# A gated delta-rule attention kernel on eight cores: products in 32-token blocks, norms folded into the step size, softplus, another order of steps

## The chip, the cores and the metric

One Trainium2 chip, all 8 cores, one program. A core has five engines with their own queues: PE (TensorE), DVE (VectorE), ACT (ScalarE), POOL (GpSimd) and SP (SyncE, which issues the DMAs here). Each queue runs in order; steps on different engines are tied together by semaphores. The metric is the device time in microseconds of the slowest core. Each core computes the output of 128 tokens (two sequences of 512 tokens, four cores each), but runs the recurrence over all 512 tokens that lie before and in its part (padded with zeros in front), so the cores do the same work and exchange nothing.

## What is computed

```
x  = hidden (2, 512, 256);  xn = layernorm(x)
q, k, v = silu(conv4(xn @ Wq)), silu(conv4(xn @ Wk)), silu(conv4(xn @ Wv))   # 16 heads of 128
g    = -exp(A_log) * softplus(xn @ Wfa @ Wfb + dt_bias)
beta = sigmoid(xn @ Wb)
q, k = l2norm(q) * 128**-0.5, l2norm(k)
for t:  S = S * exp(g_t)                       # per head, S is 128 x 128
        u = (v_t - k_t S) * beta_t;  S = S + k_t u;  o_t = q_t S
o = rmsnorm(o) * o_norm_w * sigmoid(xn @ Wga @ Wgb);  s = o @ Wo
f = top-8-of-64 experts(xn) + shared expert(xn);  out = x + s * silu(f)
```

Everything is float32.

## The kernel before

The 16 heads are the units u of a software pipeline. The recurrence of a head is done in four chunks of 128 tokens. Inside a chunk the triangular system is built and inverted by doubling: `level(u, l)` for l = 0 to 6 multiplies keys by queries whose distance lies in a block pair of size s = 2^l; between levels `keys(u, l)` on POOL and `queries(u, l)` on DVE multiply half of the keys and queries by decay products (`total`, POOL), so that no exponent overflows. `keep` (DVE, a masked copy) takes what is valid out of PSUM into `Bt` and `Pt`. The inverse grows level by level: `inv_w` (PE), `copy_w` (ACT), `inv_t` (PE), `inverse` (DVE, a masked copy into `Tt`), `turn_t` (DVE, a transpose by 32 x 32 blocks). Then follow the serial steps of the four chunks: `solve` (PE), `copy_u` (ACT), `grow` (PE), `state` (DVE), `old` (PE), `right` (DVE), and for the last chunk `read_out` and the gated norm (`out_square` to `out_project`).

In `level`, keys and queries of levels 0 to 4 are whole chunks: level 0 is one product of elementwise pairs (POOL, `pair`) with a matrix of ones, level 1 uses folded copies (`fold`, `fold_copy`), levels 2 to 4 load 128 x 128 weights and stream 64 columns of which the mask keeps the blocks on the diagonal. Results are 256 columns wide. Only levels 5 and 6 and the inverse use tiles of the array. The norms of q and k are sums over partitions: squares on POOL, products with 128 x 128 ones on PE (`norm_k`, `norm_q`), Ln and Exp over all 512 and 128 columns on ACT, and multiplications on DVE (`unit_k`, `unit_q`); `beta_k` (POOL) multiplies by beta, which a DMA spreads over the partitions. The softplus is put together from Abs, Relu, Exp, Ln, Square and a polynomial for small values (ACT and DVE, names ending in `_z`), because exp and ln share one table set. ScalarE loads a table set three times in each cycle: silu, sigmoid, and back to exp and ln.

Each engine has a loop over i = 0 to 19, whose body is a list of steps `run(step, i - lag, ...)` written out by hand; that list is the order on the engine, and one pass through it is called a cycle here. Every cycle advances all heads by one stage: projections of head i, levels of head i - 2, serial steps of head i - 3. The same holds on all engines, so in the steady state one cycle is the time for one head.

## Time and profile before

| | before |
|---|---|
| median of 3 runs | 522.66 us (522.16 to 527.22) |
| profiled execution, its own time | 522.99 us |
| span of its slowest core (core 1) | 521.2 us (cores: 512.2 to 521.2) |
| PE busy, share of the span | 458.0 us, 88% |
| DVE | 417.4 us, 80% |
| ACT | 307.3 us, 59% |
| POOL | 231.6 us, 44% |
| DMA, mean of the core's 16 engines | 20.6% on the main queue |
| TensorE clock granted, mean | 0.939 of full speed |

A busy PE is a PE with a matmul in flight; since the ends of matmuls are modelled and overlap the next ones, the distance from one start to the next tells what a step occupies in the queue. The trace of the slowest core is read below.

### The profile page before, as it was taken

Reading aid. Unit: us, or ns where it says so; the run is one execution under the profiler, and the core shown is the slowest. Engines: PE = TensorE matmul, PEld = TensorE weight load, DVE = VectorE, ACT = ScalarE, POOL = GpSimd, SP = SyncE. Lnnn points to the kernel's source line nnn. Section 1 sums busy time; section 2 is a strip of 40 time slices with the busy share of each in tenths; the row PEclk is TensorE's granted clock in tenths of the full one; section 3 lists DMA queues with packets and bytes.
Section 4 is the critical chain, followed back from the end, with each engine's and each line's share of the span. In section 5 each row is a group of like instructions: output and inputs, shape, how many; then the busy total and the mean of one; then the engine's idle time right before and its main releaser. Section 6 shows DMA issues by size and latency. Waiting matters only on the chain.

```text
span 521.2 us, 16410 instructions; the slowest of 8 cores (512.2 to 521.2 us)
## 1 busy us (share of the span) xinstructions
PE 458.0 (88%) x6103; PEld 330.5 (63%) x6103; DVE 417.4 (80%) x1002; ACT 307.3 (59%) x626; POOL 231.6 (44%) x382
## 2 busy tenths in 40 slices
PE   0686598999999999999999999999999999989964
PEld 0442375867676776767676858585858676767742
DVE  2463679489898989898989898989898998978721
ACT  2157364565858584858585757666675859563122
POOL 4202436155454636364545363736454554636300
PEclk9998888599999999999999999999999999986975
DMA  7302950300403040404040302122120401000000
GB/s 217 121 0 67 225 180 2 96 29 1 134 2 134 2 134 2 135 1 134 3 134 3 119 16 88 48 66 70 33 103 9 148 22 31 3 13 1 13 1 10
DMA packets 17309, 33.26 MB, mean 64 GB/s; under 512 B 1472, under 2 KB 8640, under 8 KB 17104
## 3 DMA queue, kind: packets, MB, share of 16 engines
q1 hardware_dynamic: 17232, 32.22, 20.6%
q8 instruction: 50, 0.82, 0.6%
q14 instruction: 27, 0.22, 0.1%
HBM read 32.02 MB, written 0.20 MB: 62 GB/s over the span
## 4 chain that ended last, share of the span: by engine, by line
PE 45%; DVE 29%; issue 14%; ACT 5%; DMA 3%; SPq 2%; DVEq 1%; POOL 0%; ACTq 0%; POOLq 0%
PE FB L579 7%; PE LV L409 6%; DVE KpQ L779 4%; PE FB L332 3%; PE LV L398 3%; DVE act_v L729 3%; PE ACC L587 2%; PE CHB L533 2%; PE IA L452 2%; DVE Bt L789 2%; PE IA L481 2%; PE FB L343 2%; DVE lz L707 2%; DVE kn L746 2%; DVE hz L695 2%
## 5 line engine op out<-in xcount | busy, mean ns | idle before, releaser
L1248 POOL TENSOR_TENSOR Ks<-Ks,tot 128x256 f32<-128x256 f32 x96 | 68.2, 711 | 181.6 <-PE LV L409 124.1
L1117 ACT ACTIVATE W<-IA 128x256 f32<-128x256 f32 x80 | 30.5, 382 | 90.6 <-PE IA L452 61.3
L789 DVE COPY_PREDICATED Bt<-mask,LV 128x256 f32<-128x256 uint32 x80 | 34.4, 429 | 34.9 <-PE LV L409 34.0
L409 PE MATMUL LV<-KpQ,Ks 128*128 128x64 f32 (+1 forms) x384 | 55.0, 288 | 0.0
L409 PEld LDWEIGHTS LV<-KpQ,Ks 128*128 128x128 f32 x384 | 49.2, 200 | 1.1
L779 DVE TENSOR_TENSOR KpQ<-KpQ,tot 128x320 f32<-128x320 f32 x96 | 47.9, 499 | 0.0
L579 PE MATMUL FB<-xT,gu 128*128 128x128 f32 x256 | 39.0, 301 | 2.8 <-DMA gu<-wgu 2.8
L579 PEld LDWEIGHTS FB<-xT,gu 128*128 128x128 f32 x256 | 34.5, 210 | 5.6 <-DMA gu<-wgu 4.3
L332 PE MATMUL FB<-xT,wpc 128*128 128x512 f32 x64 | 37.0, 666 | 0.0
L817 DVE COPY_PREDICATED Tt<-mask,IA 128x256 f32<-128x256 uint32 x80 | 34.6, 432 | 2.5 <-PE IA L481 1.3
L729 DVE SCALAR_TENSOR_TENSOR act_v<-FB,wpc,act_v 128x511 f32<-128x511 f32 (+2 forms) x48 | 35.3, 736 | 1.1 <-ACT act_v L1048 1.0
L721 DVE SCALAR_TENSOR_TENSOR act_k<-FB,wpc,act_k 128x511 f32<-128x511 f32 (+2 forms) x48 | 35.3, 736 | 0.2 <-ACT act_k L1043 0.2
L1235 POOL TENSOR_TENSOR tot<-tot 128x160 f32<-128x160 f32 (+2 forms) x96 | 33.8, 352 | 2.5
L1225 POOL TENSOR_TENSOR Ks<-kn,bb 128x512 f32<-128x512 f32 x16 | 22.2, 1389 | 28.3 <-DVE kn L746 20.0
L323 PE MATMUL FB<-xT,wpc 128*128 128x512 f32 x64 | 34.4, 628 | 0.0
L846 DVE STREAM_TRANSPOSE T<-Tt 128x512 f32<-128x512 f32 x48 | 33.9, 705 | 0.6
L546 PEld LDWEIGHTS CHB<-U,ksT 128*128 128x128 f32 x96 | 16.6, 203 | 26.1 <-ACT U L1133 22.5
L546 PE MATMUL CHB<-U,ksT 128*128 128x128 f32 x96 | 21.4, 307 | 9.0 <-ACT U L1133 8.9
L1133 ACT ACTIVATE U<-CHB 128x128 f32<-128x128 f32 x64 | 17.5, 274 | 20.0 <-PE CHB L533 19.2
L516 PEld LDWEIGHTS CHB<-S,KpQ 128*128 128x128 f32 x96 | 16.7, 203 | 16.9 <-DVE S L865 15.2
L760 DVE SCALAR_TENSOR_TENSOR KpQ<-kn,E 128x512 f32<-128x512 f32 x16 | 27.0, 1687 | 0.0
L796 DVE COPY_PREDICATED Pt<-mask,LV 128x64 f32<-128x64 uint32 x112 | 26.4, 236 | 0.1
(178 smaller groups left out, 1197.2 us busy)
## 6 DMA issues: line engine op xcount, KB each, us to landing
wpc<-wproj SPq DMA_DIRECT2D x16, 518.0 KB, 3.6
gu<-wgu SPq DMA_DIRECT2D x16, 512.0 KB, 6.2
dw<-wdown SPq DMA_DIRECT2D x16, 256.0 KB, 4.0
bb<-beta_rows SPq DMA_DIRECT2D x16, 256.0 KB, 5.3
wbc<-route_rows SPq DMA_DIRECT2D x2, 1024.0 KB, 12.7
wo<-wout SPq DMA_DIRECT2D x16, 128.0 KB, 6.1
mask<-masks SPq DMA_DIRECT2D x1, 1120.0 KB, 11.6
xw<-x SPq DMA_DIRECT2D x1, 512.0 KB, 6.9
```

The source lines that it names most:

```text
L323: m = mm(FB[1][:, :], weight(u, 2 + k), xT[:, k, :], start=k == 0, stop=k == KT - 1)
L332: m = mm(FB[2][:, :], weight(u, 4 + k), xT[:, k, :], start=k == 0, stop=k == KT - 1)
L409: m = mm(to, chunk(Ks(u), c), q, start=True, stop=True)
L546: mm(ch_s, chunk(ksT(u), c), U(2 * u + c % 2), start=True, stop=True).then_inc(done[f"grow{c}"], 1)
L579: m = mm(FB[0][:, (g * PPU + a) * TAIL:(g * PPU + a + 1) * TAIL], gu[:, u % 2, a, k, g, :], xT[:, k, T0:SEQ], start=k == 0, stop=k == KT - 1)
L721: stt(act_k(u)[:, j:SEQ], FB[1][:, 0:SEQ - j], tap_of(u, 1, TAPS - 1 - j), act_k(u)[:, j:SEQ], ALU.mult, ALU.add).then_inc(done[f"conv_k{j ...
L729: stt(act_v(u)[:, j:SEQ], FB[2][:, 0:SEQ - j], tap_of(u, 2, TAPS - 1 - j), act_v(u)[:, j:SEQ], ALU.mult, ALU.add).then_inc(done[f"conv_v{j ...
L779: tt(q, q, by.to_broadcast([P, (EXT - lo) // (2 * s), s]), ALU.mult).then_inc(done[f"queries{l}"], 1)
L789: ve.copy_predicated(second(Bt(u, l), s), split(mask[:, l, 0:SEQ // 2].bitcast(U32), s), split(bank[:, 0:SEQ // 2], s))
L817: ve.copy_predicated(second(Tt(u), s), split(mask[:, l, 0:SEQ // 2].bitcast(U32), s), split(src, s))\
L846: t = ve.transpose(T(u), Tt(u))
L1248: tt(k, k, by.to_broadcast([P, hi // (2 * s), s]), ALU.mult).then_inc(done[f"keys{l}"], 1)
```

## The change

The function computed stays the same. The parts:

- **Compact blocks.** Levels 0 to 4 are products of 32-token blocks: `level` loads 32 columns of keys (a 128 x 32 tile of the array, at one of four column groups) and streams 16 columns of queries, 32 for the last chunk, 16 products for a level (level 0 has 4 more for the diagonal). Results are 64 columns wide instead of 256, so `keep_b`, `inverse` and `turn_t` work on 64 or 128 columns. `pair`, `fold` and `fold_copy` go. The inverse gets a level 1 on PE (`inv_w1`, `inv_t1`) and `inv_x`/`copy_x` in the place of `turn_half`/`copy_half`. At the end `quads` (four small copies, ACT) puts the blocks into the full matrix `Tf`.
- **Norms in the step size.** k and q stay unnormalized; `norms` is 20 products of 128 x 32 squares with one column of ones, which give one number for each token on its own partition. beta / |k|^2 multiplies the small results (`keep_b`, `copy_u`), |k| multiplies v (`copy_v`, `right`), and |q| goes into the epsilon of the output norm. Eleven operations on 1 to 5 columns (DVE) and four on ACT replace the wide ones. `norm_k`, `norm_q`, `unit_k`, `unit_q`, `beta_k`, `square_k`, `square_q`, `load_beta` go.
- **Softplus.** ACT's Softplus function replaces the six passes of ACT and three of DVE; the output gate is exp(-softplus(-x)).
- **Output.** The output of the last chunk has tokens on partitions, so that its norm is a sum along a row (`out_square` with an accumulator); a transpose (`turn_o`, `copy_o`) goes ahead of `out_project`.
- **Order.** Every engine has a new list; the loops run to 21, a head is in flight for more than four cycles of PE.

The diff, cut to its core:

```diff
-            def norm_q(u):
-                after(pe, "square_q", u)
-                after(pe, "conv_k3", u)
-                mm(FB[1][:, 0:TAIL], ones, sq_q(u), start=True, stop=True).then_inc(done["norm_q"], 1)
+            def norms(u):
+                after(pe, "square", u)
+                after(pe, f"keep_p{SMALL_LEV}", u - 1)
+                after(pe, f"keep_b{SMALL_LEV}", u - 1)
+                for c in range(NX):
+                    for b in range(NB):
+                        m = mm(norm_bank[block_of(b), c:c + 1], chunk(sq(u), c)[:, block_of(b)], ones,
+                               start=True, stop=True)
+                m.then_inc(done["norms"], 1)
...
-                    mm(bank[:, 0:HEXT + TAIL], ones, pairs(u), start=True, stop=True).then_inc(done["level0"], 1)
-                    return
...
-                        mm(bank[:, c * HALF:(c + 1) * HALF], chunk(Kf(u), c), Qf(u)[:, c * HALF:(c + 1) * HALF],
-                           start=True, stop=True)
-                    mm(split(bank[:, SEQ // 2:HEXT], s), Ks(u)[:, T0:SEQ], second(KpQ(u)[:, SEQ:EXT], s),
-                       start=True, stop=True).then_inc(done["level1"], 1)
-                    return
...
+                    for c in range(NC):
+                        n = 1 if c < NC - 1 else 2
+                        at = c * HT
+                        for b in range(NB):
+                            m = mm(packed(bank[block_of(b), at:at + n * HT], n, s), k[:, c, b, :],
+                                   seconds(q[:, c:c + n, b, :], s), start=True, stop=True)
+                    if l == 0:
+                        for b in range(NB):
+                            m = mm(diag_bank[block_of(b), :], k[:, NC - 1, b, :], k[:, NC, b, :],
+                                   start=True, stop=True)
+                m.then_inc(done[f"level{l}"], 1)
...
-                stt(KpQ(u)[:, 0:SEQ], kn(u), -1.0, E(u)[:, 0:SEQ], ALU.mult, ALU.mult).then_inc(done["decay_k"], 1)
-                tt(KpQ(u)[:, SEQ:EXT], qn(u), E(u)[:, T0:SEQ], ALU.mult).then_inc(done["decay_q"], 1)
+                tt(KpQ(u), kq(u), E(u), ALU.mult).then_inc(done["decay"], 1)
...
+                ve.reciprocal(step_c(u), norm_eps(u)[:, 0:NC]).then_inc(done["recip_n"], 1)
+                tt(step_c(u), step_c(u), beta[:, :, u], ALU.mult).then_inc(done["scale_n"], 1)
...
-                    ve.copy_predicated(second(Bt(u, l), s), split(mask[:, l, 0:SEQ // 2].bitcast(U32), s),
-                                       split(bank[:, 0:SEQ // 2], s))
...
+                    stt(split(B0[:, :], HT), split(bank[:, 0:NC * HT], HT), -1.0,
+                        step_c(u).to_broadcast([P, NC, HT]), ALU.mult, ALU.mult).then_inc(done["keep_b0"], 1)
+                after(ve, f"inv_w{l}", u - 1)
+                if l < SMALL_LEV:
+                    src = packed(src, NC, s)
+                    by = step_c(u).to_broadcast([P, NC, HT // s, s])
+                tt(to, src, by, ALU.mult).then_inc(done[f"keep_b{l}"], 1)
...
-                ve.copy_predicated(second(Tt(u), s), split(mask[:, l, 0:SEQ // 2].bitcast(U32), s), split(src, s))\
+                    ve.copy_predicated(seconds(TP(u)[:, 0:NC, :], s),
+                                       packed(mask[:, l, :, :].rearrange("p c t -> p (c t)").bitcast(U32), NC, s),
+                                       packed(src, NC, s)).then_inc(done[f"inv{l}"], 1)
...
-                tt(kf[:, :, 0], k[:, :, 1], below[:, :, 0], ALU.mult).then_inc(done["fold_mul0"], 1)
-                tt(qf[:, :, 1], q[:, :, 2], below[:, :, 1], ALU.mult).then_inc(done["fold_mul1"], 1)
-                tt(kf[:, :, 0], kf[:, :, 0], k[:, :, 0], ALU.add)
-                tt(qf[:, :, 1], qf[:, :, 1], q[:, :, 3], ALU.add).then_inc(done["fold"], 1)
...
-                    t = ve.transpose(T(u), Tt(u))
-                else:
-                    t = ve.transpose(first(T(u), TILE), first(Tt(u), TILE))
+                    ve.transpose(Tr[:, :, :].rearrange("p c t -> p (c t)"),
+                                 TP(u)[:, 0:NC, :].rearrange("p c t -> p (c t)")).then_inc(done[f"turn_t{l}"], 1)
...
-                tt(R(2 * u + c % 2), chunk(vT(u), c), ch_r, ALU.add).then_inc(done[f"right{c}"], 1)
+                stt(R(2 * u + c % 2), chunk(vT(u), c), key_len(u)[:, c:c + 1], ch_r, ALU.mult, ALU.subtract)\
...
-                A(relz(u), FB[0][:, :], ACT.Relu, bias=exp_a_dt[:, u:u + 1], scale=exp_a[:, u:u + 1])\
-            def exp_z(u):
-                A(ez(u), ez(u), ACT.Exp, scale=-1.0).then_inc(done["exp_z"], 1)
-                A(lz(u), ez(u), ACT.Ln, bias=one).then_inc(done["log_z"], 1)
-                A(hz(u), ez(u), ACT.Square, bias=poly_bias, scale=3.0 ** -0.5).then_inc(done["square_z"], 1)
-                A(small(u), ez(u), ACT.Relu, scale=-1.0, bias=small_bound).then_inc(done["small_z"], 1)
+            def plus_z(u):
+                table(SOFTPLUS)
+                after(ac, "project_z", u)
+                after(ac, "exp_e", u - 2)
+                after(ac, "tail_e", u - 2)
+                A(lz(u), FB[0][:, :], ACT.Softplus, bias=dt_bias[:, u:u + 1]).then_inc(done["plus_z"], 1)
...
+                table(SOFTPLUS)
...
+                table(LOGEXP)
+                A(gate(u), gate(u), ACT.Exp, scale=-1.0).then_inc(done["gate_exp"], 1)
...
+                table(LOGEXP)
+                A(E(u)[:, 0:SEQ], lz(u), ACT.Exp, scale=neg_exp_a[:, u:u + 1]).then_inc(done["exp_e"], 1)
+                A(E(u)[:, SEQ:EXT], lz(u)[:, T0:SEQ], ACT.Exp, scale=neg_exp_a[:, u:u + 1]).then_inc(done["tail_e"], 1)
...
+                table(SILU)
+                A(kq(u), kq(u), ACT.Silu).then_inc(done["silu_kq"], 1)
...
+                A(sq(u), kq(u), ACT.Square).then_inc(done["square"], 1)
...
+                table(SILU)
...
-                ac.preload_act_table_set(LOGEXP)
...
-                A(first(W(u), s), split(bank_w, s), ACT.Copy).then_inc(done[f"copy_w{l}"], 1)
+                    A(firsts(Ws[:, :, :], s), packed(bank_w[:, 0:NC * HT], NC, s), ACT.Copy, scale=-1.0)\
...
+                A(T64[snd, :, 0:TILE], bank_w[snd, CH:2 * CH].rearrange("p (c t) -> p c t", c=NC), ACT.Copy)\
...
+                for b in range(NB):
+                    m = A(Tf(u)[block_of(b), :, block_of(b)], TP(u)[block_of(b), :, :], ACT.Copy)
...
-                A(U(2 * u + c % 2), ch_u, ACT.Copy).then_inc(done[f"copy_u{c}"], 1)
+                A(U(2 * u + c % 2), ch_u, ACT.Copy, scale=step_c(u)[:, c:c + 1]).then_inc(done[f"copy_u{c}"], 1)
...
+                table(LOGEXP)
+                after(ac, "eps_n", u)
+                A(key_len(u), norm_eps(u)[:, 0:NC], ACT.Ln).then_inc(done["log_n"], 1)
...
+                after(ac, "out_var", u)
+                A(out_len(u), out_var(u), ACT.Ln).then_inc(done["out_log"], 1)
...
-                A(orn[:, :], orn[:, :], ACT.Exp, scale=-0.5).then_inc(done["out_rsqrt"], 1)
+                A(out_len(u), out_len(u), ACT.Exp, scale=-0.5).then_inc(done["out_rms"], 1)
...
-                tt(sq_k(u), act_k(u), act_k(u), ALU.mult).then_inc(done["square_k"], 1)
-                tt(sq_q(u), act_q(u), act_q(u), ALU.mult).then_inc(done["square_q"], 1)
-                tt(Ks(u), kn(u), bb[:, u % 2, :], ALU.mult).then_inc(done["beta_k"], 1)
...
-                tt(split(pairs(u)[:, 0:SEQ // 2], 1), q[:, 0:SEQ // 2, :], k, ALU.mult)
-                tt(split(pairs(u)[:, SEQ // 2:HEXT], 1), q[:, SEQ // 2:HEXT, :], first(tail, 1), ALU.mult)
-                tt(pairs(u)[:, HEXT:HEXT + TAIL], qn(u), tail, ALU.mult).then_inc(done["pair"], 1)
-                gp.tensor_copy(split(Kf(u), 4)[:, :, 1], split(Ks(u), 4)[:, :, 1])
-                gp.tensor_copy(split(Qf(u), 2)[:, :, 0], split(KpQ(u)[:, 0:SEQ], 4)[:, :, 2]).then_inc(done["fold_copy"], 1)
...
+                gp.tensor_copy(TP(u)[:, 0:NC, :], ident32s).then_inc(done["fresh"], 1)
```

Three places of the order. First PE, from the last but one serial step to the product of level 0; names are tile of PSUM, operands, shape. Before:

```order
L533 MATMUL CHB<-R,Tt 128x128
L393 MATMUL LV<-pairs,const_sb 128x448
L502 MATMUL FB<-const_sb,Ks 128x128 x3
L481 MATMUL IA<-Tt,W 32x32 x8
L556 MATMUL CHB<-KpQ,S 128x128
L557 MATMUL CHB<-Pt,U 128x128
L491 MATMUL FB<-const_sb,act_v 128x128 x4
L398 MATMUL LV<-Qf,Kf 128x64 x4
L400 MATMUL LV<-KpQ,Ks 128x64
```

and after the change (L435 and L439 are level 0, L396 the norms):

```order
L538 MATMUL CHB<-R,Tf 128x128
L377 MATMUL FB<-xT,wpc 128x512
L516 MATMUL FB<-const_sb,kq 128x128 x3
L548 MATMUL CHB<-U,ksT 128x128
L435 MATMUL LV<-KpQ,kq 32x16 x12
L435 MATMUL LV<-KpQ,kq 32x32 x4
L439 MATMUL LV<-kq 32x32 x4
L396 MATMUL LV<-const_sb,sq 32x1 x20
```

The product of 448 columns (L393), the folded level 1 (L398, L400), the half transposes (L423) and, elsewhere in the cycle, the two wide norm products have gone; level 0 and the norms are 40 products of 128 x 32 weights.

Second PE, at the first step of the inverse. Before, from the inverse at level 2 (L447, L476) around level 3 (L409):

```order
L447 MATMUL IA<-T,Bt 32x16 x16
L533 MATMUL CHB<-vT,Tt 128x128
L409 MATMUL LV<-KpQ,Ks 128x64 x3
L409 MATMUL LV<-KpQ,Ks 128x128
L546 MATMUL CHB<-U,ksT 128x128
L476 MATMUL IA<-Tt,W 32x16 x16
```

and after the change, the inverse at level 1 (L467, L491) around level 3 (L435):

```order
L538 MATMUL CHB<-vT,Tf 128x128
L467 MATMUL IA<-Tr,Bs 32x16 x16
L435 MATMUL LV<-KpQ,kq 32x16 x12
L435 MATMUL LV<-KpQ,kq 32x32 x4
L491 MATMUL IA<-TP,Ws 32x16 x16
L548 MATMUL CHB<-U,ksT 128x128
L386 MATMUL FB<-xT,wpc 128x131 x2
L387 MATMUL FB<-wpc,ga 128x128
L527 MATMUL CHB<-S,KpQ 128x128
```

A level in the place of L409 now has 16 products instead of four, with a quarter of the weights' columns, and stands between `inv_w` and `inv_t` of the level below as before.

Third ACT, where table sets are loaded. Before, all three loads of a cycle stand around the silu steps:

```order
L1117 ACTIVATE W<-IA 128x64x4
L1133 ACTIVATE U<-CHB 128x128
L1069 ACT_TABLE_LOAD
L1069 ACTIVATE sg<-FB 128x256
L1071 ACTIVATE act_k<-act_k 128x512
L1073 ACTIVATE act_q<-act_q 128x128
L1075 ACTIVATE act_v<-act_v 128x512
L1083 ACT_TABLE_LOAD
L1083 ACTIVATE gate<-gate 128x128
L1084 ACT_TABLE_LOAD
```

After the change there are five in a cycle; here are two of them, between the copies of the inverse (Ws, L1148) and of the chunks (U, L1189):

```order
L1148 ACTIVATE Ws<-IA 128x32x2
L1189 ACTIVATE U<-CHB,scal 128x128
L1058 ACT_TABLE_LOAD
L1090 ACTIVATE E<-lz,neg_exp_a 128x512
L1091 ACTIVATE E<-lz,neg_exp_a 128x128
L1148 ACTIVATE Ws<-IA 128x16x4
L1106 ACTIVATE kq<-FB,wpc 128x128
L1189 ACTIVATE U<-CHB,scal 128x128
L1058 ACT_TABLE_LOAD
L1074 ACTIVATE gate<-FB 128x128
L1148 ACTIVATE Ws<-IA 128x8x8
L1058 ACT_TABLE_LOAD
```

Each of the six copies of the inverse in a cycle now has other steps in front of it, and five of the six have a table load between them and the copy before.

## Rows read from the trace of the kernel before

**Rows 1.** Stretches: length, busy us (instructions) of PE, PEld, DVE, ACT, POOL; clock, DMA.
```profile
81.00:109.00 28.00, 26.41 (x241) 20.73 (x239) 18.87 (x41) 13.23 (x25) 11.01 (x19) 0.70 0.17 58
...
272.80:300.10 27.30, 26.12 (x379) 19.07 (x379) 25.15 (x62) 18.60 (x39) 14.02 (x24) 1.00 0.19 66
...
468.00:495.00 27.00, 26.20 (x457) 20.49 (x457) 20.69 (x56) 7.70 (x20) 12.91 (x24) 0.82 0.02 7
```

**Rows 2.** Single lines L316, L393, L568: ns min/median/max, first and last start (us).
```profile
L316 PE MATMUL FB<-fa,wpc x32: 592/644/1190, 27.0 to 441.0; 128*128 128x512 f32 x32
...
L393 PE MATMUL LV<-pairs,const_sb x32: 539/542/954, 53.6 to 475.7; 128*128 128x448 f32 x32
...
L568 PE MATMUL ACC<-wo,osc x32: 379/382/797, 128.8 to 516.5; 128*128 128x256 f32 x32
```

**Rows 3.** Chain that ended last, one cycle: start us, us on the chain, what.
```profile
258.36 1.10 PE LV L398 x8
259.47 0.22 PE LV L400 x2
259.69 0.34 PE FB L423 x4
...
260.90 0.22 PE CHB L563 x2
...
262.62 1.09 PE LV L409 x8
...
266.62 0.89 PE LV L409 x8
```

**Rows 4.** PE in order of time, one cycle: start us, us, line, tile, shape, count.
```profile
249.39 1.12 PE L316 MATMUL FB<-fa,wpc 128*128 128x512 f32 x2
...
255.11 0.92 PE L393 MATMUL LV<-pairs,const_sb 128*128 128x448 f32 x2
255.86 0.49 PE L502 MATMUL FB<-const_sb,Ks 128*128 128x128 f32 x3
...
274.53 1.02 PE L352 MATMUL FB<-sq_k,const_sb 128*128 128x512 f32 x2
275.49 0.50 PE L412 MATMUL LV<-KpQ,Ks 128*32 128x32 f32 x16
275.91 0.49 PE L533 MATMUL CHB<-R,Tt 128*128 128x128 f32 x2
276.33 0.44 PE L447 MATMUL IA<-T,Bt 32*32 32x16 f32 x32
276.70 1.12 PE L316 MATMUL FB<-fa,wpc 128*128 128x512 f32 x2
```

**Rows 5.** Groups by line and form, DVE: busy us, mean ns, idle before.
```profile
L760 DVE SCALAR_TENSOR_TENSOR KpQ<-kn,E 128x512 f32<-128x512 f32 x16 | 27.0, 1687 | 0.0
...
L707 DVE COPY_PREDICATED lz<-small,hz 128x512 f32<-128x512 uint32 x16 | 12.1, 757 | 0.6
...
L746 DVE TENSOR_TENSOR kn<-act_k,rn_k 128x512 f32<-128x512 f32 x16 | 10.9, 679 | 0.1
...
L779 DVE TENSOR_TENSOR KpQ<-KpQ,tot 128x320 f32<-128x320 f32 x80 | 41.3, 516 | 0.0
```

**Rows 6.** The same view, ACT.
```profile
L1084 ACT ACT_TABLE_LOAD x16 | 20.5, 1283 | 0.3
...
L1019 ACT ACTIVATE lz<-ez,const_sb 128x512 f32<-128x512 f32 x16 | 11.4, 710 | 0.0
```

**Rows 7.** DVE and POOL in order of time: start us, us, line, what.
```profile
282.13 0.84 POOL L1248 TENSOR_TENSOR Ks<-Ks,E 128x256 f32<-128x256 f32 x1
282.17 1.16 DVE L779 TENSOR_TENSOR KpQ<-KpQ,E 128x320 f32<-128x320 f32 x1
```

**Rows 8.** Chain that ended last, late stretch at half clock: start us, us, what.
```profile
466.74 1.71 PE FB L352 x2
...
471.13 0.55 PE IA L476 x32
```

1212 lines of the change are left out of this document (620 added, 592 removed).

## Prediction

> **What bounds the kernel now.** I read the stretches first. From 109 us to 440 us every stretch of one cycle looks like the one shown in [rows 1]: of 27.30 us PE has a matmul in flight for 26.12, DVE is busy 25.15, ACT 18.60, POOL 14.02, and the clock is full. So in the steady state PE's queue sets the pace, with DVE close behind: in its order PE has 1.2 us per cycle in which nothing runs. The first product of each head (L316) confirms the length of a cycle: 249.39 to 276.70 us, 27.31 us [rows 4]. From its first start at 27.0 to its last at 441.0 us [rows 2] lie 15 cycles, 414.0 us, 4.5 us more than 15 x 27.3; that is the start, where clock and loads are worse. After 441.0 us follow 34.7 us to the last level 0 (L393, 475.7 us) and 45.5 us from there to the end of the span. The profiled execution took 522.99 us, 1.8 us more than its span of 521.2 us, and stands within 0.1% of the median 522.66 us. So I need three things: the cycle P after the change, what start and end add, and 1.8 us.
>
> **PE, the sum of its queue.** I take what a step occupies from one start to the next, or its time on the chain. What goes: the folded level 1, 1.10 + 0.22; the half transposes, 0.34; the norm product of the output, 0.22 (L563); levels 2 to 4, 1.09 + 0.89 and a third like the second, 2.87 [rows 3]; level 0, 255.11 to 255.86, 0.75; the norm product of k, 274.53 to 275.49, 0.96 [rows 4]; that of q, one 128-column product, taken as 0.22 like L563. Sum 6.7 us.
>
> What comes: the nearest row for a product of 128 x 32 weights is L412 at level 5, 16 records (two for each fp32 product) in 275.49 to 275.91, 0.42 us, for 640 streamed columns. A new level 1 to 4 has twice the records (32), but also 640 columns. The row for 32 records is L447 with 32 x 32 tiles, 276.33 to 276.70, 0.37 us, 512 columns [rows 4]. The two rows agree if streamed columns, not records, set the time, so I take 0.44 us for a level, 4 x 0.44 = 1.76. The other bound is 26 ns for each record, as in L412: 0.84 us. Level 0 has 896 columns, 0.59 (bound 1.05). The norms are 40 records of one column, 0.46 at L447's rate (bound 1.05). `inv_w1` and `inv_t1` are 2 x 0.37, `inv_x` 0.2, `turn_o` 0.22. Sum 4.0 us; with the bounds 6.5. The lower bound is that a level costs what L447's 32 records do, 0.37: 3.6 us.
>
> PE's queue then holds 26.1 - 6.7 + 4.0 = 23.4 us (23.0 to 25.9).
>
> The Trainium skill, TensorEngine Tiling (Array Packing), Instruction Overhead, speaks against this: each matmul costs about 60 cycles, so that one with a free dimension of 1 is no cheaper than one of 60. By that, an estimate, the 208 new records of levels 0 to 4 and norms would take 25 ns each, 5.2 us in place of 2.8, and the sum would be 25.8. The trace disagrees for 32 x 32 tiles (11.6 ns a record, L447, [rows 4]); for 128 x 32 weights with 16 columns no row here decides.
>
> **DVE.** It loses the two multiplications of k and its decay, 1.69 + 0.68, for one of 640 columns, 0.8 at the rate of L746; three passes of the softplus like L707, 2.3; the folding and the small unit and output products, some 2.5; and the masked copies and transposes of 256 and 512 columns become 64 and 128 (some 3). It gains eleven operations on a few columns, about 0.15 to 0.2 each, 1.9. From 25.15 that leaves 17 to 18 us. One thing works against it. When DVE and POOL both multiply in SBUF they slow each other: L779 takes 1.16 us instead of its 0.52 beside POOL's L1248 [rows 5, 7], and L760 1.69 where L746 with as many columns takes 0.68 [rows 5]. After the change `queries(l+1)` and `keys(l+1)` wait for the same level and start together, six times a cycle; at 0.6 us each DVE comes to 21 us. It is still below PE.
>
> **ACT.** Five table loads of 1.28 us in place of three, +2.6 [rows 6]. Five of the six passes of 512 columns for the softplus go, 5 x 0.71 = 3.6 [rows 6], and the wide Ln and Exp of the norms (about 2). `square`, `quads`, `tail_e`, `copy_x`, `copy_o` and the small Ln and Exp add 3.5 to 4. So ACT stays at 19 to 20 us. POOL loses squares, beta, pairs and fold copies and falls to 9 or 10. Both are covered by PE's 23.4.
>
> **Waits inside the cycle.** I laid the new lists of the four engines beside each other, with these durations. Most dependencies have room, as the list puts a level between `inv_w` and `inv_t`, and projections between the inverse steps. Three places are late. Level 1 comes on PE only 0.8 us after level 0 (behind norms and `inv_w5`), while `queries1` and `keys1` need 1.16 us for each other's company [rows 7] and some 0.3 for the ends: 0.6 us of wait. `inv_t6` waits for `copy_w6`, which stands on ACT behind `out_log`, which waits for DVE's `out_variance`, which waits for `out_square`: 0.3. `inv_t3` waits for `copy_w3` behind `gate_plus` and its table load: 0.3. With small ones, 1.4 us, about what the cycle has now (1.2). What is queued behind each is all of PE's list, so they add in full. P = 23.4 + 1.4 = 24.8 us.
>
> **Start and end.** The chain to the first projection is as before: L316's successor starts at 27.5 (estimate, from 27.0). Between the first and second head PE's list has half its steps missing, but head 0's chain to level 1 stands ahead of head 1's `project_z`; I take 17 to 18 us, and 2 more than a cycle for the next: together 15P - 5 from first to last `project_z` (bounds -8 and +4.5, what it is now). The last `project_z` to the last level 0 is 0.84 of a cycle by its place in the list. From there 45 us, now 45.5: one more step of the inverse (+1.5), no folding, smaller masks (-2). Sum: 27.5 + 15P - 5 + 0.84P + 45 + 1.8 = 69.3 + 15.84P. At P = 24.8 that is **462 us**.
>
> **Rivals.**
> - *Small matmuls are charged by the record.* With 26 ns for each (L412's rate, [rows 4]) PE's queue is 25.9 us and P 27.3 with the same waits, though some waits then vanish: P = 26.5 to 27.3, 489 to 502 us. By the page's 25 ns it would be P = 27.2, 500 us. For it: no row has 128 x 32 weights with 16 columns; against it: L447.
> - *Waits between the engines, not PE's sum, set the cycle.* If the company of POOL and DVE delays each of the four `queries` and `inverse` steps that precede `inv_w2` to `inv_w5` by 0.4 us more, or a table load is late in front of each copy of the inverse, P = 26.4 and the time 487 us. For it: DVE is 92% busy now and still makes PE wait only 1.2 us, so order can hide much; against: five loads stand where three stood. By the Trainium skill, ScalarE: Activation LUTs, What ACT_TABLE_LOAD costs, each switch has a drain of about 1.38 us besides its 1.28; by that estimate ACT would come to 26 us and be the bound, at P = 27 or more, 497 us. The trace disagrees: 0.3 us of idle time ahead of 16 loads [rows 6].
> - *Fewer waits.* P = 23.4 with no waits at all, or cheap norms: 436 to 445 us.
> - *Slower: the clock.* A half clock takes L352 from 0.96 to 1.71 us and L476 from 0.37 (as L447) to 0.55 [rows 4, 8]. In the steady state it is full now, but in the stretch from 81 to 109 us it was at 0.70 although PE was busy for 26.41 of 28 us [rows 1]. The new list has some 3 us with nothing but small tiles around level 0, norms, `inv_w5`, level 1 and `inv_t5`, with a wait in it. The time is that of before at P = 28.6. That takes 3.8 us more in each cycle, at 0.8 us per us of full-clock work about 5 of PE's 23.4 us at half clock in every cycle. At 8 us of it: P = 31, 560 us.
> - *No gain*, P near 28.3 to 28.9 by any of these together, within 1%.
>
> **How the numbers follow.** Forecast (446 to 478 us) 0.50; the two rivals with P of 26 to 27.5 (478 to 505) 0.27; fewer waits (under 446) 0.13; 505 to 517 us 0.03; within 1% 0.02; slower 0.05. A difference under 1% could not be told from none. Faster by over 1% is thus 0.93. The 8 in 10 range leaves out the lower half of the fast case and the upper part of the rivals: 438 to 498 us.
>
> **What would show it.** After: the distance between the starts of `project_z` (P) near 24.8; a level of 16 products occupies 0.44 us from start to start and the norms under 0.5; PE busy for over 90% of the cycle; DVE near 20, ACT near 19.5, POOL near 9.5 us in it; PE's largest waits at level 1 (for `keys1` or `queries1`), `inv_t6` and `inv_t3` (for the copies on ACT); clock at 1.0 from about 110 us; the last level 0 near 45 us before the end. It is wrong if a level occupies 0.8 us, if PE is busy below 85% and waits for ACT, or if the clock shows 0.5 in the steady state.

## The result and the profile after

| | before | after |
|---|---|---|
| median of the 8-core time, us | 522.79 (20 runs, 519.22 to 527.22) | 527.5 (20 runs, 524.91 to 531.68) |
| ratio to before | 1 | 1.0092, 95% interval 1.0072 to 1.0112 |
| profiled execution, us (span) | 522.99 (521.2, core 1) | 530.45 (528.5, core 3) |

The changed kernel is 0.9% slower than the one before, where 462 us had been forecast and the range ended at 498. Medians are over all executions; ratios, here and below, compare only those in the chip's faster state with such runs of the kernel before made beside them, so they differ a little from the quotient of the medians.

The page of the changed kernel, its engines, granted clock, queue 8 and the start of the chain that ended last:

```profile
span 528.5 us, 23963 instructions; the slowest of 8 cores (508.2 to 528.5 us)
PE 432.8 (82%) x9875; PEld 319.3 (60%) x9875; DVE 310.8 (59%) x1097; ACT 317.5 (60%) x692; POOL 146.2 (28%) x267
...
PEclk9986689997998989798989899897989798975555
...
q8 instruction: 80, 1.31, 1.0%
...
PE 67%; issue 12%; ACT 8%; DMA 4%; DVE 4%; POOL 3%; SPq 1%; ACTq 0%; DVEq 0%
```

DVE fell to 59% and PE to 82% of the span, so no engine is full; the clock digits go between 7 and 9 all through the steady state; and 12% of the last chain is "issue", time in which PE waited for nothing that the profile shows. The same queue in the page of the kernel before:

```profile
q8 instruction: 50, 0.82, 0.6%
```

Now one cycle, as [rows 1] had it for before. Stretches of the changed kernel, core 5, from one level 0 to the next, then core 3, in the same columns (length, busy us and count of PE, PEld, DVE, ACT, POOL; clock):

```profile
91.94:116.21 24.27, 22.05 (x614) 16.86 (x613) 17.92 (x67) 19.23 (x43) 8.94 (x16) 1.00 0.17 58
```
```profile
278.00:306.00 28.00, 23.92 (x572) 17.60 (x570) 17.49 (x63) 17.91 (x37) 8.43 (x16) 0.88 0.17 55
...
468.20:500.00 31.80, 28.55 (x606) 22.98 (x599) 14.90 (x61) 9.42 (x31) 7.93 (x13) 0.53 0.03 7
```

The first is one of the few cycles at full clock: 24.27 us, where 24.8 was forecast, with PE busy for 22.05, and with ACT at 19.2 and POOL at 8.9 us (19 to 20 and 9 to 10 were forecast) and DVE at 17.9. Most cycles are not like it. From one `project_z` (L363) to the next, the 96 steady cycles of the eight cores take 28.35 us in the mean; two of them have no half clock in them. Before, all 96 took 27.3 us, at full clock. PE in order of time, core 5, in that good cycle, where [rows 4] showed before (start, us, line, tile, shape, count, idle ahead):

```profile
91.94 0.46 PE L435 MATMUL LV<-KpQ,kq 128*32 128x16 f32 x32
92.22 0.27 PE L439 MATMUL LV<-kq 128*32 128x32 f32 x8
92.33 0.50 PE L396 MATMUL LV<-const_sb,sq 128*32 128x1 f32 x40
92.77 0.21 PE L462 MATMUL IA<-T,B 32*32 32x32 f32 x1
...
93.77 0.36 PE L435 MATMUL LV<-KpQ,kq 128*32 128x16 f32 x19 [0.57 <-POOL kq L1325]
94.50 0.32 PE L435 MATMUL LV<-KpQ,kq 128*32 128x16 f32 x13 [0.37 <-issue]
```
```profile
103.45 0.46 PE L435 MATMUL LV<-KpQ,kq 128*32 128x16 f32 x32
103.88 0.44 PE L491 MATMUL IA<-TP,Ws 32*32 32x16 f32 x32
```

A level of 16 products (L435, 103.45 to 103.88) occupies 0.43 us, the norms (L396, 92.33 to 92.77) 0.44, level 0 0.39: the prices of the forecast, 0.44, 0.46 and 0.59, or less. The wait of level 1 for `keys1` is there too, 0.57 us of the 0.6 forecast. But level 1 is cut in two: after 19 of its 32 records PE stands idle for 0.37 us, with the products of the same step, and of the same wait, behind it. PE's waits over the whole run, core 3 (waited for: us in total, times, longest):

```profile
PE LV L435 <- issue: 16.9, 22, 1.7
...
PE LV L435 <- POOL kq L1325: 8.0, 14, 0.6
PE IA L501 <- issue: 6.6, 5, 1.8
PE IA L481 <- ACT W L1136: 5.1, 14, 0.5
...
PE LV L428 <- issue: 4.2, 3, 1.5
```

The waits for `keys1` (0.57 us each) and for the copies on ACT (L481, 5.1 us in 14 waits) are those forecast and as small; the ones for "issue" are larger, and nothing like them is in the kernel before, which has two on core 1 from 60 to 440 us, of 0.28 and 0.35 us.

**Where this idle time stands.** I counted PE's records (matmuls, weight loads and its few waits, in order of start). A gap is counted here from the start of one record to the start of the next. Core 5, records whose number is 187 modulo 256, seven in a row and then every fifth:

```
record   time us   gap us  step
2491      90.03     1.16   solve
2747      94.50     0.55   level 1
3003     103.16     0.01   inv_w1
3259     106.31     0.50   inv_w2
3515     110.15     0.75   level 5
3771     115.02     0.12   project_v
4027     119.08     0.83   level 1
5307     145.00     1.05   level 1
6587     174.04     1.33   level 1
7867     201.00     1.73   level 1
```

Over the eight cores, 280 gaps between records above 0.6 us stand at record 187 modulo 256; the next remainder has 24. The Trainium skill, Trainium Architecture — The Big Picture, The software stack, says that an instruction is 64 bytes; the trace agrees: 80 packets of queue 8 carry 1.31 MB for 20,519 records (twice 9875 and 769 waits), and before 50 carry 0.82 MB for 12,960, some 64 bytes each. One packet of 16,384 bytes is thus 256 instructions.

At the 376 boundaries with a gap above 0.15 us (60 to 440 us, eight cores) PE resumed 2.4 us (median; 2.3 to 2.8 from the tenth to the ninetieth percentile) after a packet had started; two packets never start less than 3.28 us apart; and where the gap is over 1 us, the packet starts 1.5 us (median) after PE crossed the boundary before. So, as an estimate from these, where 256 instructions hold less than some 3.8 us of work, PE runs out of them.

Of the 306 stretches between boundaries with less, 278 end with a gap. That is not the whole rule: 98 of the 235 longer ones end with one too. In 83 of these the stretch held over 4.2 us of work (median 5.8) and the packet started late, 4.2 us (median) after the boundary before, with PE resuming 2.4 us after its start as elsewhere; they hold 70 of the 340 us of gaps. Why it starts late there is open. Before, in the same time, no two boundaries were under 5.6 us apart.

From one `project_z` to the next PE now has 1276 records (805 before), 4 fewer than 5 x 256, so the boundaries fall on the same steps in cycle after cycle and creep by four records. (The expectations below say 1282 and a drift of 2, a miscount of mine.)

**The clock.** Core 3, PE in order of time and stretches, around the first fall in the steady state:

```profile
122.25 0.52 PE L516 MATMUL FB<-const_sb,kq 128*128 128x128 f32 x3 [0.44 <-issue]
...
124.76 0.38 PE L435 MATMUL LV<-KpQ,kq 128*32 128x16 f32 x24 [0.57 <-POOL kq L1325]
126.11 0.33 PE L435 MATMUL LV<-KpQ,kq 128*32 128x32 f32 x8 [0.96 <-issue]
```
```profile
121.80:125.20 3.40, 2.33 (x126) 2.00 (x125) 2.37 (x8) 2.85 (x8) 1.63 (x2) 1.00 0.03 7
125.20:132.00 6.80, 5.89 (x42) 3.98 (x43) 1.88 (x8) 2.16 (x6) 1.56 (x5) 0.50 0.01 4
```

PE was idle for a third of the stretch up to 125.2 us, with a supply gap (ahead of L516) and the wait for `keys1` close together, and a second gap of 0.96 us began as the clock fell; then the clock stands at 0.50 (1.2 of 2.4 GHz) for 6.8 us. That recurs in nearly every cycle; it is 4.5 us of half clock per cycle in the mean. Of the 89 falls from 95 to 420 us on the eight cores, 78 have a gap above 0.35 us at a boundary in the 4 us before them, and the other 11 lie inside one.

### The profile page after: what moved, and what is told of

It reads as the page before. It is cut to its first block, busy times and chain, and to the rows that moved or that the text cites. A ratio compares the mean times of both kernels' runs of the same rounds, so it can differ in the third digit from the quotient of the medians.

```text
span 528.5 us, 23963 instructions; the slowest of 8 cores (508.2 to 528.5 us)
## 1 busy us (share of the span) xinstructions
PE 432.8 (82%) x9875; PEld 319.3 (60%) x9875; DVE 310.8 (59%) x1097; ACT 317.5 (60%) x692; POOL 146.2 (28%) x267
## 3 DMA queue, kind: packets, MB, share of 16 engines
q8 instruction: 80, 1.31, 1.0%
## 4 chain that ended last, share of the span: by engine, by line
PE 67%; issue 12%; ACT 8%; DMA 4%; DVE 4%; POOL 3%; SPq 1%; ACTq 0%; DVEq 0%
PE LV L435 6%; PE FB L369 6%; PE CHB L538 5%; PE FB L377 5%; PE IA L491 5%; PE CHB L527 4%; PE FB L363 4%; PE IA L467 4%; PE FB L573 3%; POOL kq L1325 3%; PE ACC L581 3%; ACT L1058 3%; PE CHB L548 3%; DMA gu<-wgu 3%; PE ACC L566 3%
## 5 line engine op out<-in xcount | busy, mean ns | idle before, releaser
L1325 POOL TENSOR_TENSOR kq<-kq,tot 128x256 f32<-128x256 f32 x96 | 72.3, 754 | 265.2 <-PE LV L435 197.2
L1189 ACT ACTIVATE U<-CHB,scal 128x128 f32<-128x128 f32 x64 | 23.4, 366 | 98.0 <-PE CHB L538 98.0
L435 PE MATMUL LV<-KpQ,kq 128*32 128x16 f32 (+1 forms) x2560 | 43.2, 192 | 30.4 <-issue 16.9
L435 PEld LDWEIGHTS LV<-KpQ,kq 128*32 128x32 f32 x2560 | 32.1, 115 | 40.8 <-issue 23.6
L874 DVE SCALAR_TENSOR_TENSOR R<-vT,scal,CHB 128x128 f32<-128x128 f32 x48 | 15.9, 331 | 44.8 <-PE CHB L527 44.7
L698 DVE SCALAR_TENSOR_TENSOR kq<-FB,wpc,kq 128x511 f32<-128x511 f32 (+2 forms) x48 | 35.1, 732 | 7.2 <-ACT kq L1096 7.2
L1148 ACT ACTIVATE Ws<-IA 128x64 f32<-128x64 f32 x64 | 14.1, 220 | 37.7 <-PE IA L467 37.7
L467 PEld LDWEIGHTS IA<-Tr,Bs 32*32 32x32 f32 x2048 | 23.5, 111 | 20.9 <-issue 15.0
L491 PE MATMUL IA<-TP,Ws 32*32 32x16 f32 x2048 | 30.8, 183 | 6.4 <-ACT Ws L1148 3.4
L491 PEld LDWEIGHTS IA<-TP,Ws 32*32 32x32 f32 x2048 | 23.8, 110 | 14.4 <-issue 6.5
L467 PE MATMUL IA<-Tr,Bs 32*32 32x16 f32 x2048 | 30.1, 184 | 2.0 <-issue 2.0
L1310 POOL TENSOR_TENSOR tot<-tot 128x160 f32<-128x160 f32 (+2 forms) x96 | 29.9, 312 | 2.6
L538 PE MATMUL CHB<-R,Tf 128*128 128x128 f32 x96 | 26.5, 366 | 2.0 <-issue 1.1
L527 PE MATMUL CHB<-S,KpQ 128*128 128x128 f32 x96 | 26.5, 365 | 1.6 <-DVE S L885 0.9
```

The costliest lines, as they stand in the source:

```text
L435: m = mm(packed(bank[block_of(b), at:at + n * HT], n, s), k[:, c, b, :], seconds(q[:, c:c + n, b, :], s), start=True, stop=True)
L467: m = mm(split(bank_w[own, c * HT:(c + 1) * HT], s), Bs[own, l, c, :], first(Tr[own, c, :], s), start=True, stop=True)
L491: m = mm(split(bank_t[own, c * HT:(c + 1) * HT], s), Ws[own, c, :], second(TP(u)[own, c, :], s), start=True, stop=True)
L527: mm(ch_r, chunk(KpQ(u), c), S(2 * u + c % 2), start=True, stop=True).then_inc(done[f"old{c}"], 1)
L538: mm(ch_u, Tf(u)[:, c, :], R(2 * u + c % 2) if c else chunk(vT(u), 0), start=True, stop=True)\
L1325: tt(k, k, by.to_broadcast([P, hi // (2 * s), s]), ALU.mult).then_inc(done[f"keys{l}"], 1)
```

## The experiments

**First round: is it the clock, and is it the stretch of small tiles?** Two theories, one of the clock and one of waits between the engines, stood against each other, and the supply had not been seen yet. The first kernel moves one long product into the stretch:

```diff
                 run(inv_w, i - 3, 5)
+                run(project_k, i - 1, 0)
                 run(level, i - 2, 1)
...
                 run(solve, i - 4, 3)
-                run(project_k, i - 1, 0)
```

> The changed kernel with one row of PE's order moved: the first half of project_k (one product of 128 x 512, about 0.96 us) stands ahead of level 1, between inv_w5 and the wait for keys1, no longer ahead of read_out. Same work. Theory A (the clock): in the changed kernel TensorE's clock falls to half at the end of the stretch of level 0, norms, inv_w5, level 1, inv_x and inv_t5, which holds nothing but small tiles and a wait, once in a cycle; with a wide product in its middle it stays at full, the cycle falls from about 28.5 to about 24 us and the time from 527 to about 465 to 475 us. Theory B (the new lists of the engines wait for each other and PE's clock only follows its waits): one product moved changes nothing, 520 to 530 us. Theory C (the move itself hurts, since what stood behind project_k is now earlier and late in another place): over 530 us.

Measured: 515.06 us, ratio to before 0.9812 (0.9731 to 0.9892), between what the two theories said. Then a useless product (zeros as weights, 256 columns, added to the accumulator) in the gap, and the same one behind the expert products (`run(filler, i - 2)` behind `run(expert_gate_up, i - 1, 0)`):

```diff
+            def filler(u, cols=256):
+                mm(ACC[:, 0:cols], zeros[:, :], xT[:, 0, 0:cols], start=False, stop=False)
...
                 run(inv_w, i - 3, 5)
+                run(filler, i - 2)
                 run(level, i - 2, 1)
```

> The changed kernel with work added: ahead of each level 1, PE multiplies 256 columns by a matrix of zeros and adds the result to the experts' accumulator (0.43 us, result unchanged), in the place where it waits about 0.9 us for keys1. Theory A (the clock falls for want of wide work in this stretch): the clock stays at full in the steady state for most of the cycles and the time falls to 465 to 490 us although there is more work. Theory B (waits between the engines set the cycle): no change or up to 7 us more, 527 to 534 us.

Measured: 519.05 us, 0.9896 (0.9843 to 0.9949). More work, less time, but far less of a gain than the theory of the clock had said.

> The same added product of 256 columns by zeros, put behind the products of the experts, where PE's list is dense. Theory A with the place deciding: the clock falls as before, 0.43 us more in each of 16 cycles, 530 to 537 us. A variant of A (PE's mean work over the whole cycle decides, not the stretch): the clock improves as in the other place, under 500 us. Theory B: 527 to 534 us.

Measured: 527.7 us, 1.0086 (1.0041 to 1.013). By the times the place of the long product matters. The traces do not bear out that it does so through the clock: with either filler a steady cycle has about as much half clock, 3.1 us in the gap and 3.2 elsewhere, against 4.5 without. And 42 of the first kernel's 96 cycles have no half clock and still take 26.6 us. The clock was half of the answer at most. The fillers also bring the count per cycle from 1276 to 1280, so that the boundaries no longer creep, which mixes these two runs with what follows.

**The kernel before, with tiny and with dense products.** 128 products of 32x32 weights (off-diagonal blocks of the identity, so zeros) on 16 columns per cycle:

```diff
+                for n in range(128):
+                    own = slice(n % 4 * TILE, (n % 4 + 1) * TILE)
+                    nxt = slice((n + 1) % 4 * TILE, ((n + 1) % 4 + 1) * TILE)
+                    mm(ACC[own, 0:16], ident[own, nxt], xT[own, 0, 0:16], start=False, stop=False)
```

> The kernel before with 128 products of 32 x 32 tiles with 16 columns added in each of 16 cycles, behind out_norm; their weights are zeros and the accumulator they go to is unchanged. At 11.6 ns a record this is 3.0 us of PE without a gap. Theory A, that small tiles count for little even when PE's queue is full: the clock, which was at full in the whole steady state, falls once in each cycle, and the time rises by 3.0 us plus 3 to 5 us a cycle, to 610 to 645 us. Rival (only PE standing idle lowers the clock): the clock stays at 1.0, 3.0 us a cycle, 565 to 572 us.

Measured: 682.2 us, 1.3033 (1.287 to 1.3196), more than either theory allowed. The cycle grew from 27.3 to 36.95 us for 3.0 us of work, and has 10.4 us of half clock where there was none. PE's waits, core 2:

```profile
PE ACC L315 <- issue: 34.0, 17, 2.8
```

L315 is the tiny product: 2 us of idle time each cycle in the middle of products that wait for nothing. The control has nearly the same work in 12 instructions in place of 512. It multiplies by the identity and so adds to the experts' accumulator, which makes its output another one; its time alone is of use:

```diff
+                for n in range(3):
+                    mm(ACC[:, :], ident, xT[:, 0, :], start=False, stop=False)
```

> The kernel before plus 3 products of 128x128 weights on 512 columns per cycle into the accumulator (12 more instructions, about 2.9 us of TensorE's work; they add to the accumulator, so the output is not the reference's): the control for the kernel before with 128 tiny products, which took 3.0 us of work, 512 instructions, and cost 9.6 us a cycle. Theory supply: no idle time at boundaries, granted clock as in the kernel before (0.94 to 0.95), cycle 27.3 + 2.9 = 30.2 us, 560 to 575 us. Rival, more load on TensorE of any form lowers its clock: 600 to 680 us.

Measured: 560.37 us, 1.0714 (1.0616 to 1.0812), as forecast, at a clock of 0.951 to 0.967, with 29.9 us in the mean and no half clock in any of the 96 steady cycles. Work in long products costs what it is; in 512 tiny instructions it cost three times that. The kernel before can be given the illness of the one after. This pair does not tell apart whether its clock fell by the gaps or by the small tiles.

**Fewer instructions for the same result.**

```diff
                 for c in range(NX):
-                    for b in range(NB):
-                        m = mm(norm_bank[block_of(b), c:c + 1], chunk(sq(u), c)[:, block_of(b)], ones,
-                               start=True, stop=True)
+                    m = mm(norm_bank[:, c:c + 1], chunk(sq(u), c), ones, start=True, stop=True)
```

> The changed kernel with the norms as 5 products of 128x128 weights in place of 20 of 128x32: the same result with 60 fewer instructions of TensorE (matmul and load records) per cycle. New theory, supply: in the trace of the changed kernel TensorE stands idle for 0.2 to 2.6 us at a time without a wait that the profile shows, nearly always after the same number of its instructions modulo 256, and resumes about 2.4 us after a 16.4 KB packet of queue 8 (80 of them; 16384/256 = 64 bytes an instruction) has started; the packets are never closer than 3.3 us and each starts 1 to 1.6 us after the last boundary was crossed. So 256 instructions can't run in less than about 3.8 us, and this idle time (37 to 47 us per core) is also what lets the clock fall. It expects per cycle 0.3 us less work, 0.5 us less of that idle time and half a microsecond less of half clock: about 27.2 us instead of 28.35, 505 to 515 us. Rival, clock alone (small tiles lower the clock and the idle time is a by-product): 20 fewer tiny products of 256 change little, 520 to 527. Rival, waits between engines set the cycle: norms hide behind the wait for keys of level 1, no change, 525 to 530.

Measured: 503.13 us, 0.9582 (0.9505 to 0.966): 24 us off for 60 of 1276 instructions, a little more than any of the theories allowed. It is not less work: PE is busy for 23.1 us in this kernel's full-clock cycles, against 22.0 to 22.4 in those with 20 norm products. A cycle has 1216 now, 4.75 x 256, so a step meets the same boundary in one cycle of four only; that this is the larger part of the gain is argued, not tested apart.

**The order spread out.** Long products are put between the small steps; two of the places are shown (besides, the expert products go ahead of level 4 and of `inv_w3`, `project_v` ahead of level 5 and of `inv_t4`, `turn_k` ahead of `solve2`):

```diff
                 run(inv_w, i - 3, 5)
+                run(out_project, i - 5)
+                run(project_k, i - 1, 0)
                 run(level, i - 2, 1)
+                run(project_z, i - 1)
                 run(inv_x, i - 3)
...
-                run(expert_down, i - 3)
                 run(solve, i - 3, 0)
...
                 run(inv_t, i - 2, 1)
+                run(expert_down, i - 3)
                 run(grow, i - 3, 0)
```

First with the 20 norm products, then with 5:

> The changed kernel with only TensorE's order altered: long products (project_z, project_k, project_v, out_project, expert products, turn_k) are put between the runs of small tiles so that hardly any 256 instructions in a row have less than 3.8 us of work; the work and the number of instructions are the same. Theory supply: the idle time at the boundaries falls from 2.6 us to under 1 us per cycle and the clock hardly falls any more: cycle 25 to 26.2 us, 472 to 492 us. Rival, small tiles lower the clock by themselves: the long products shorten each run of them, so the clock may recover too, but the boundary idle time stays, cycle 26.5 to 27.5, 497 to 512. Rival, waits between engines: the moved products make DVE and ScalarE late (expert hidden, conv_k), cycle 28 or more, 520 to 545.

> Both together: the spread order and the norms as 5 products. Theory supply: idle time at the boundaries under 0.5 us per cycle, work 0.3 us less, clock full in nearly every cycle as in the kernel before: cycle 24.7 to 25.5 us, 462 to 480 us, which is the forecast of the blind prediction. Rival, small tiles lower the clock by themselves: 495 to 510. Rival, waits between engines: 515 to 540.

Measured: 571.58 us (1.0979; 1.0878 to 1.108) and 579.98 us (1.1089; 1.0995 to 1.1183), both far worse. The second one's PE waits, core 2:

```profile
PE CHB L546 <- ACT U L1187: 14.7, 32, 0.5
...
PE CHB L536 <- ACT oscT L1219: 9.9, 15, 0.9
PE CHB L536 <- DVE R L872: 7.9, 18, 0.4
PE CHB L554 <- ACT U L1187: 7.3, 16, 0.5
```

The supply idle did go, from 3.3 us per cycle to 1.0 and 0.24, as its theory said. But the third rival on record, waits between engines, won, and by more than its own range: `solve`, `grow` and `old` now follow each other with nothing between, and PE waits for each copy on ACT and DVE. Two findings stand: in this kernel the long products are cover for the state chain; and there was more half clock (6.0 and 6.2 us per cycle) although the small tiles were broken up and the supply hardly stalled. In the second, 6 of 89 falls have a boundary gap above 0.35 us in the 4 us before them. So the clock falls without supply gaps too, in cycles whose idle time is mostly waits for other engines. That the small tiles have no part in it is not shown.

**The decisive run: the same cycles, shifted against the 256.** 32 useless tiny products, 128 instructions, issued once:

```diff
+            def shift(u):
+                for n in range(32):
+                    own = block_of(n % NB)
+                    mm(ACC[own, 0:16], zeros[own, 0:TILE], xT[own, 0, 0:16], start=False, stop=False)
...
+                if i == 3:
+                    shift(0)
                 run(project_z, i - 1)
```

> The changed kernel with 32 tiny products (32x32 weights of zeros on 16 columns, 128 instructions of TensorE, about 0.75 us) issued once, ahead of the project_z of head 2; the steady cycles are untouched. A cycle has 1282 instructions of TensorE, 2 more than 5 x 256, so today's boundaries fall at nearly the same places in every cycle, one of them inside level 1. Theory supply (TensorE stops at every 256th instruction when the last 256 took under 3.8 us): after the shift the boundaries fall 128 instructions earlier in each cycle, level 1 holds none in the first half of the run, and the idle time without a wait moves to other steps (inv_w5, level 5, inv_t3); its sum per cycle is another, by my count of the work between boundaries about 1 us less: 505 to 520 us. Rival, the idle time belongs to the step (tiny tiles, its wait for keys, the weight loads): it stays in level 1, and the time is 527 plus 1, 525 to 531 us.

Measured: **488.98 us**, 0.9372 (0.9302 to 0.9442): adding 128 useless instructions took 38.5 us off. PE in order of time, core 3, and PE's waits:

```profile
167.00 0.36 PE L401 MATMUL LV<-const_sb,sq 128*32 128x1 f32 x21
168.14 0.35 PE L401 MATMUL LV<-const_sb,sq 128*32 128x1 f32 x19 [0.78 <-issue]
```
```profile
PE LV L401 <- issue: 8.7, 11, 2.6
```

The gap now cuts the norms (L401) after 21 of 40 records, and none of core 3's waits for issue is at a level of 16 products (now L440). Over the eight cores most of the idle time is in the norms, and not in the three steps that the expectation named. Then the period:

> 16 tiny products, 64 instructions, once. Theory supply: the boundaries stand 64 instructions earlier in each cycle, so what was in level 1 is in inv_w5 or at the end of the norms; somewhere between the two: 495 to 525 us, the idle time in inv_w5 and norms. Rival, delay or warming: half of the gain of 128, 505 to 510 us, with the idle time still in level 1.

> 48 tiny products, 192 instructions, once. Theory supply: the boundaries stand in level 0 and, in the other dense stretch, 192 instructions earlier (64 later than at first, seen from the next boundary): between the two again, 490 to 520 us, no idle time in level 1 until the slow drift of 2 instructions a cycle brings it there. Rival, delay or warming: 485 to 500 us.

> As the shift by 128, but 64 tiny products, 256 instructions, once. Theory supply: the boundaries fall where they fell without a shift, so the time is that of the changed kernel plus the 1.5 us of the products: 524 to 533 us, with the idle time back in level 1. Rival, the useless products help by delaying the first heads or by warming the clock: 256 help as much as 128, 485 to 500 us.

What the traces give for the five (gaps at the boundaries from 95 to 420 us and means per steady cycle, over eight cores, counted from the records; a gap can hold a wait for `keys1` too):

```
shift   time us  ratio (95% interval)      gaps us  cycle us  half clock  most gaps in
0       527.5    1.0092 (1.0072-1.0112)    38.3     28.35     4.5         level, inv_x
64      513.57   0.98   (0.9761-0.9839)    32.0     26.78     3.1         inv_w, inv_t
128     488.98   0.9372 (0.9302-0.9442)    21.3     25.27     1.9         norms
192     504.6    0.9623 (0.9569-0.9677)    27.1     26.25     2.4         inv_t, level 0
256     530.3    1.0125 (1.0094-1.0155)    38.1     28.00     4.1         level, inv_x
```

With 256 the old time is back, with the old places, and PE's waits on core 3 read as they did without a shift:

```profile
PE LV L440 <- issue: 16.9, 21, 1.7
...
PE LV L440 <- POOL kq L1332: 7.5, 13, 0.6
```

That the extra products help by delaying or warming anything is refuted. I had expected 505 to 520 us for 128 and got less: the gaps fell by 1.6 us per cycle where I had counted 1, and 2.6 us of half clock went with them. The places came out in part only: for 64 the gaps are in the steps of `inv_w` as said, but also in `inv_t` and level 1, and not in the norms; for 192 in level 0 as said, but more in `inv_t`.

**Two moves on top of the wide norms**, each alone and both together:

```diff
                 run(inv_w, i - 3, 5)
+                run(project_k, i - 1, 0)
                 run(level, i - 2, 1)
...
                 run(project_z, i - 1)
-                run(out_project, i - 5)
                 run(solve, i - 4, 3)
-                run(project_k, i - 1, 0)
+                run(out_project, i - 5)
                 run(read_out, i - 4)
```
```diff
                 run(level, i - 2, 4)
+                run(expert_gate_up, i - 1, 0)
                 run(inv_t, i - 2, 2)
...
                 run(old, i - 3, 2)
-                run(expert_gate_up, i - 1, 0)
```

> Norms as 5 products, and project_k's first half moved ahead of level 1, with out_project moved behind solve3 so that read_out keeps something ahead of it. Theory supply: the densest 256 instructions (level 0 to inv_t5) get 0.7 us more work: idle time at boundaries from 1.7 to about 1.4 us a cycle, half clock a little less, cycle 26.4 to about 25.9: 490 to 500 us. Rival, the order found with the kernel is already the best and each move makes a new wait in the state chain: 503 or more.

> Norms as 5 products, and only the second expert product (expert_gate_up 0, 0.89 us, 16 instructions) moved from behind old2 to between level 4 and inv_t2, where no step of the state chain loses its cover. Theory supply: the dense stretch inv_w2, level 4, inv_t2, inv_w3 gets 0.9 us more per 256 instructions: idle time at boundaries from 1.7 to about 1.2 us a cycle, cycle about 25.7: 488 to 498 us. Rival, waits: plus_z or the hidden expert values come late, 503 to 515.

> Norms as 5 products, project_k's first half ahead of level 1 (out_project behind solve3) and the second expert product between level 4 and inv_t2: the two moves, measured alone at 499 and 502 us, together. Theory supply: idle time at boundaries about 1 us a cycle, 485 to 498 us. Rival, the moves only trade idle time for waits: 499 to 505 us.

Measured: 499.28 (0.9582; 0.9505 to 0.9658), 501.53 (0.9549; 0.9496 to 0.9601) and 506.4 us (0.968; 0.9622 to 0.9739). None can be told from the wide norms alone (0.9582), and the two together missed the 485 to 498 us expected. The gaps fell, 1.72 us per cycle to 1.63, 1.31 and 1.13, but the mean cycle hardly did: 26.4 us for the wide norms, then 26.4, 26.1 and 26.3. In the first, other idle time took their place: its full-clock cycles took 25.5 us where the wide norms have 24.7. The best of all is the shift by 128, 6.3% below before.

## Why the prediction was wrong

**Right: the price of the small products, the waits named, ACT and POOL.** A least-squares fit over the 480 steady cycles of the five kernels of the table gives cycle = 23.1 us + 0.50 x half clock + 0.88 x gaps, with 0.4 us of scatter. The level and norm terms came within 0.1 us, level 0 within 0.2, ACT as said, POOL at 8.9 for 9 to 10; DVE was 3 us cheaper than said (17.9 for 21), because 0.6 us of mutual slowing was charged to each of six pairs. It did not come, as the group of these passes on the page after shows:

```profile
L773 DVE TENSOR_TENSOR KpQ<-KpQ,tot 128x320 f32<-128x320 f32 x96 | 49.9, 520 | 41.0 <-PE LV L435 32.6
```

520 ns in the mean stand beside L779's 516 before [rows 5].

**Right by luck: 24.8 us for a cycle at full clock.** Such cycles take 24.2 to 24.9 us in the kernels of the table, but 1.5 to 2.3 us of that are supply gaps, which were not in the sum. PE is busy in them for 22.0 to 22.4 us, where its queue had been put at 23.4 (26.12 before, by the same count, for the 26.1 it started from), and some 0.4 to 0.5 us are other waits, for 1.4. So the queue was put 1.0 to 1.4 us too high and the waits some 0.9, and without the supply limit the cycle would be near the fit's 23.1. Only 0.2 of it is level 0; where the rest lies was not looked for. (Two of the sum's bounds are also added up 0.1 us low, 6.5 for 6.6 and 3.6 for 3.7.)

**Wrong: "P = 23.4 + 1.4 = 24.8", the list of what can delay PE.** It held waits for other engines only. Left out was the supply of instructions, a cost put at nothing: 3.3 us of gaps per cycle, 2.9 us by the fit. The prediction counted the new records (208 in levels and norms) and asked only what each costs PE, 25 or 12 ns. The first rival had the right unit and the wrong price: no record is dear, but 256 of them in less than 3.8 us are. A sign stood in the page: 50 packets of queue 8, 256 instructions each. That a limit on their supply was near could not be read from it: no two boundaries of the steady state were under 5.6 us apart, and no row of before shows the 3.8 us.

**Wrong: the clock.** "Clock at 1.0 from about 110 us" failed. The slower rival had the right stretch (level 0, norms, `inv_w5`, level 1, `inv_t5`), but a chance of 0.05, because the stretch seemed to have only 0.6 us of wait in it. With the supply gap of 0.4 to 1.7 us beside that wait it has more. The rival also asked more of the clock than it gave: 5 us of work at half clock, which are 9 us of time at its rate, for 3.8 us a cycle. Measured are 4.5 us of time at half clock, and by the fit they cost 2.2 us per cycle. Neither alone gives the result: 23.1 + 2.9 + 2.2 = 28.2, measured 28.35.

**Wrong: the end.** By the prediction's own formula, on core 3: first `project_z` 23.1 us (forecast 27.5), first to last 422.7 (15P - 5 = 367), last `project_z` to last level 0 21.8 (20.8), and from there 60.9 us where 45 was forecast. The sum of the misses, -4.4 + 55.7 + 1.0 + 15.9 = 68.2, added to 462 gives 530.2 for the profiled 530.45. What the rows show to differ there is the clock: compare the stretch from 468.2 us above, clock 0.53, with the one after the last level 0 of the kernel before:

```profile
475.70:500.00 24.30, 22.54 (x390) 18.00 (x388) 16.59 (x47) 7.44 (x21) 7.97 (x18) 0.96 0.03 8
```

At half clock a level takes 0.58 us and each step of the state chain, which nothing covers there, 0.8. Why it does not recover while PE is busy for 28.6 of 31.8 us was not tried.

**The outcome in the terms of the forecast.** 0.9% slower lies within 1%, which had a chance of 0.02; the time lies 29.5 us above the range. The range was drawn from record costs and waits between engines alone, so no bound of it could reach a cause outside that list.

Left open: how much of the half clock comes from the gaps and how much from waits that were there anyway. The two go together in the five kernels of the fit, so its split between them is an estimate, and no run of the changed kernel was free of both; in the spread orders the clock fell with hardly any gaps.

## What to carry to other kernels

Count the instructions of an engine between two points and not only their time: where 256 of TensorE's (an fp32 product here is two matmuls and two weight loads) held less than some 3.8 us of work, it stood idle at the boundary in nine of ten cases, and the clock mostly fell around such places. Read "issue" in the waits of the busiest engine as a finding, and look whether it comes back at the same count. If a cycle's count is close to a multiple of 256, an edit anywhere, even a useless one, moves the boundaries for the rest of the run, so a difference of some per cent between two orders is no proof that one is better until it has been timed at another shift.

## What was not expected of the hardware

- TensorE's instructions arrive in packets of 256. No packet started less than 3.28 us after the last, and the engine went on 2.4 us (median) after the start of the one before its gap.
- 128 useless instructions issued once changed the time from 527.5 to 489.0 us, 256 brought it back to 530.3.
- The granted clock fell to 1.2 GHz once in nearly every cycle, behind or in gaps of mostly 0.7 to 1.9 us, with PE busy for 82% of the span.
- 128 tiny products, 3.0 us of work, cost 9.6 us a cycle in a kernel that had next to no such gaps before.
